# Sparse attention over a graph, with residual and layer norm: outputs, one-hots and part of a compare change engines

### What is the reference?

```python
# x (4096, 256) f32, adj (4096, 4096) int32 with about 2 ones in a row, W (256, 256) f32
Wh = x @ W.T
norms = norm(Wh, axis=1, keepdims=True)
sim = Wh @ Wh.T / (norms * norms.T + 1e-8)
mask = (adj > 0) | eye(4096)
alpha = softmax(where(mask, sim, -inf), axis=1)
out = layernorm(x + alpha @ Wh)      # eps 1e-5, no scale or offset
```

### What does the change do?

- The four output buffers `yo` and the four buffers `u` are gone. VectorE writes the sum with X into `X[:, t, :]` itself, ScalarE normalises it there with `Identity` and a bias (mean times -1 / standard deviation, a new small VectorE operation `shift`), and the store reads X.
- ScalarE compares 3072 columns of each tile (two parts of 1536), VectorE the last 1024. Since VectorE's result is plus or minus 0.5 where ScalarE's is plus or minus 1, the packing weights of those columns are doubled. An adjacency buffer is released, and a tile packed, when both parts are done.
- The one-hot `Oc` is built by GpSimd for tiles 0 to 13, and by VectorE from tile 14 on.
- The ring of gather buffers has eight places in place of six. GpSimd builds the one-hots ahead of the gathers of a slot. The slots of the stages stay, but for the output of even tiles, and for the variance.

```diff
-GR = 6
+GR = 8
+QA = 3072
+OC_V = 14
 # sync
-                    wait(sp, cmp_done, t - NA + 1)
+                    wait(sp, cmp_a, t - NA + 1)
+                    wait(sp, cmp_v, t - NA + 1)
                     sp.dma_start(adjb[:, t % NA, :], adj_t[:, t, :]).then_inc(adj_loaded[t % NA], 16)
...
-                    sp.dma_start(out_t[:, t, :], yo[:, t % NY, :]).then_inc(stored[t % NY], 16)
+                    sp.dma_start(out_t[:, t, :], X[:, t, :]).then_inc(stored, 16)
 # gpsimd
+                for t in [t for t in tiles(s, "spread") if t < OC_V]:
+                    ...
+                    pool.tensor_scalar(Oc[:, t % 2, :], row1_no[:], einf[:, t, E_ROW:E_ROW + 1], we[:, t, 2:3],
+                                       ALU.is_equal, ALU.mult).then_inc(o_ready, 1)
                 (the gathers)
-                    pool.tensor_scalar(Oc[:, t % 2, :], ...).then_inc(o_ready, 1)
-                    pool.tensor_scalar(yo[:, t % NY, :], u[:, t % 4, :], nm[:, t:t + 1], rstd[:, t:t + 1],
-                                       ALU.add, ALU.mult).then_inc(yo_ready, 1)
 # scalar
-                lo = h * N // 2
+                lo = h * QA // 2
...
-                part = act.activation(mask[:, t % 2, lo:lo + N // 2], adjb[:, t % NA, lo:lo + N // 2], ACT.Sign,
+                part = act.activation(mask[:, t % 2, lo:lo + QA // 2], adjb[:, t % NA, lo:lo + QA // 2], ACT.Sign,
                                       bias=neg_half[:, 0:1])
...
+                for t in tiles(s, "out"):
+                    wait(act, shift_s, t // 2 + 1)
+                    act.activation(X[:, t, :], X[:, t, :], ACT.Identity, scale=rstd[:, t:t + 1],
+                                   bias=nm[:, t:t + 1]).then_inc(yo_ready, 1)
 # vector
+            def compare(t):
+                wait(dve, adj_loaded[t % NA], 16 * (t // NA) + 16)
+                wait(dve, packed, t - 1)
+                dve.tensor_scalar(mask[:, t % 2, QA:N], adjb[:, t % NA, QA:N], 0.0, 0.5, ALU.is_gt, ALU.subtract).then_inc(cmp_v, 1)
+            def spread(t):
+                wait(dve, list_s, listed(batch_of[t], "einf"))
+                wait(dve, out_done, t - 1)
+                dve.tensor_scalar(Oc[:, t % 2, :], row1_no[:], einf[:, t, E_ROW:E_ROW + 1], we[:, t, 2:3],
+                                  ALU.is_equal, ALU.mult).then_inc(o_set, 1)
...
-                        wait(dve, yo_ready, t - 3)
-                        dve.scalar_tensor_tensor(out=u[:, t % 4, :], in0=X[:, t, :], scalar=out_ps[t % 2][:, D:D + 1],
+                    dve.scalar_tensor_tensor(out=X[:, t, :], in0=X[:, t, :], scalar=out_ps[t % 2][:, D:D + 1],
                                              in1=out_ps[t % 2][:, 0:D], op0=ALU.mult, op1=ALU.add).then_inc(u_s, 1)
...
-                        dve.tensor_scalar(nm[:, t - 1:t + 1], mv[:, t - 1:t + 1, 0], -1.0, None, ALU.mult).then_inc(var_s, 1)
+            def shift(t):
+                wait(dve, rstd_s, t // 2 + 1)
+                dve.scalar_tensor_tensor(out=nm[:, t:t + 2], in0=mv[:, t:t + 2, 0], scalar=-1.0, in1=rstd[:, t:t + 2],
+                                         op0=ALU.mult, op1=ALU.mult).then_inc(shift_s, 1)
 # vector, in a slot: compare(s) stands after the second dot product and the moments
                 products(1)
                 place(4)
                 moment(2)
+                if s < T:
+                    compare(s)
                 place(5)
                 products(2)
```

More of the change, by code:

```diff
@@ L36 @@
 NA = 4
-NY = 4
+QA = 3072
 NT = 4
-GR = 6
+GR = 8
+PACK, FIND = 1, 1
 BATCHES = [(t, 4) for t in range(0, 32, 4)]
 PROJ = [14, 6, 6, 6]
-PACK, FIND = 1, 1
-LIST, RANK, SELECT, GATHER = 2, 3, 4, 5
-PRODUCT, DOT, MASK, SPREAD, SUM, MOMENTS, VAR, OUT = 9, 10, 11, 12, 13, 14, 15, 17
+LIST, RANK, SELECT = 2, 3, 4
+PRODUCT, DOT, MASK, SPREAD, SUM, MOMENTS, VAR, SHIFT, OUT = 1, 2, 3, 4, 5, 6, 7, 8, 9
+OC_V = 14
+GATHERS = [t + 8 for t in range(32)]
 LIST_OPS = ["p0", "r1", "mn", "p1", "sm", "r2", "d0", "p2", "d1", "r3", "lt", "ovr", "v16", "v32", "ovk",
@@ L80, in gnn_layer, with tiles, pairs @@
             batch_of[t0 + j] = b
-    last_of = {t0 + nb - 1: b for b, (t0, nb) in enumerate(BATCHES)}
-    gather_slot = {t0 + j: t0 + nb - 1 + GATHER + j for t0, nb in BATCHES for j in range(nb)}
-    assert all(gather_slot[t] == t + 8 for t in range(T))
+    last = [t0 + nb - 1 for t0, nb in BATCHES]
+    list_slot = [t + LIST for t in last]
+    rank_slot = [t + RANK for t in last]
+    select_slot = [t + SELECT for t in last]
+    slot_of = {name: [0] * T for name in ("gather", "product", "dot", "mask", "spread", "sum", "moments", "var", "shift", "out")}
+    slot_of["gather"] = GATHERS
+    assert GATHERS == sorted(GATHERS) and all(GATHERS[t] > select_slot[batch_of[t]] for t in range(T))
+    for t in range(T):
+        own, odd = slot_of["gather"][t], slot_of["gather"][t | 1]
+        slot_of["product"][t] = own + PRODUCT
+        slot_of["dot"][t] = own + DOT
+        slot_of["mask"][t] = odd + MASK
+        slot_of["spread"][t] = max(own + SPREAD, odd + MASK)
+        slot_of["sum"][t] = slot_of["spread"][t] + SUM - SPREAD
+        slot_of["moments"][t] = slot_of["spread"][t] + MOMENTS - SPREAD
+    for t in range(T):
+        for name, d in (("var", VAR), ("shift", SHIFT)):
+            slot_of[name][t] = slot_of["moments"][t | 1] + d - MOMENTS
+        slot_of["out"][t] = max(slot_of["shift"][t], slot_of["moments"][t] + OUT - MOMENTS)
+    SLOTS = slot_of["out"][T - 1] + 1
+    def tiles(s, stage):
+        return [t for t in range(T) if slot_of[stage][t] == s]
+    def pairs(s, stage):
+        return [t - 1 for t in range(1, T, 2) if slot_of[stage][t] == s]
     def listed(b, op):
@@ L196, in gnn_layer @@
         adj_loaded = [sem(f"adj_loaded{i}") for i in range(NA)]
-        cmp_done = sem("cmp_done")
+        cmp_a = sem("cmp_a")
+        cmp_v = sem("cmp_v")
         packed = sem("packed")
@@ L212, in gnn_layer @@
         o_ready = sem("o_ready")
+        o_set = sem("o_set")
         out_done = sem("out_done")
@@ L220, in gnn_layer @@
         rstd_s = sem("rstd_s")
+        shift_s = sem("shift_s")
         yo_ready = sem("yo_ready")
-        stored = [sem(f"stored{i}") for i in range(NY)]
+        stored = sem("stored")
         flag_s = sem("flag_s")
@@ L238, in gnn_layer @@
         sm = sb("sm", [P, 4])
+        u_d = [xT[:, k, :] for k in range(2)]
+        y_d, x_d = [wsb[:, k, :] for k in range(2)]
         turn_ps, nrow_ps = pack_ps
@@ L303, in _ @@
                 if t < T:
-                    wait(sp, cmp_done, t - NA + 1)
+                    wait(sp, cmp_a, t - NA + 1)
+                    wait(sp, cmp_v, t - NA + 1)
                     sp.dma_start(adjb[:, t % NA, :], adj_t[:, t, :]).then_inc(adj_loaded[t % NA], 16)
-                t = tile_at(s, OUT)
-                if t is not None:
+                for t in tiles(s, "out"):
                     wait(sp, yo_ready, t + 1)
-                    sp.dma_start(out_t[:, t, :], yo[:, t % NY, :]).then_inc(stored[t % NY], 16)
-            for i in range(NY):
-                sp.wait_ge(stored[i], 16 * (T // NY))
+                    sp.dma_start(out_t[:, t, :], X[:, t, :]).then_inc(stored, 16)
+            sp.wait_ge(stored, 16 * T)
             with sp.If(overflowed(sp)):
@@ L380, in _ @@
             for s in range(SLOTS):
-                b = batch_at(s, RANK)
-                if b is not None:
+                for b in [b for b in range(NB) if rank_slot[b] == s]:
                     t0, nb = BATCHES[b]
@@ L385, in _ @@
                     pool.tensor_copy(info[:, b % 2, 0:nb, I_NORM], Wh[:, t0:t0 + nb, D + 1]).then_inc(norm_in, 1)
-                t = tile_at(s, 8)
-                if t is not None:
+                for t in [t for t in tiles(s, "spread") if t < OC_V]:
+                    wait(pool, exp_s, t // 2 + 1)
+                    wait(pool, list_s, listed(batch_of[t], "einf"))
+                    wait(pool, out_done, t - 1)
+                    pool.tensor_scalar(Oc[:, t % 2, :], row1_no[:], einf[:, t, E_ROW:E_ROW + 1], we[:, t, 2:3],
+                                       ALU.is_equal, ALU.mult).then_inc(o_ready, 1)
+                for t in tiles(s, "gather"):
                     g = t % GR
@@ L436, in project, with offsets, rows, select @@
                 last.then_inc(wh_done, 1)
+            def offsets(b):
+                nb = BATCHES[b][1]
+                wait(pe, list_s, listed(b, "rank"))
+                wait(pe, w_ready, 1)
+                pe.matmul(off_ps[:, 0:nb], tri[:], rank[:, 0:nb, KEYS - 1], start=True, stop=True).then_inc(off_done, 1)
+            def rows(b):
+                nb = BATCHES[b][1]
+                wait(pe, list_s, listed(b, "ge"))
+                pe.matmul(row_ps[:, 0:nb * P], ones_b[:], GE[:, 0:nb, :].rearrange("p j e -> p (j e)"),
+                          start=True, stop=True).then_inc(row_done, 1)
+            def select(b):
+                t0, nb = BATCHES[b]
+                wait(pe, list_s, listed(b, "R"))
```

(179 more changed lines are left out.)

87 lines of the change are left out of this document (8 added, 79 removed).

### What does the profiler show before the change?

The page is one execution under the profiler, slowest core; times in us unless marked ns, Lnnn a source line. Parts: engine busy times, 40 slices in busy tenths (PEclk is TensorE's granted clock), DMA queues, the critical chain, the costliest instruction groups (busy, mean ns, idle before and its releaser), DMA issues.

```text
span 282.0 us, 4415 instructions
## 1 busy us (share of the span) xinstructions
PE 202.6 (72%) x1142; PEld 163.0 (58%) x1150; DVE 170.3 (60%) x807; ACT 182.5 (65%) x316; POOL 162.3 (58%) x214
## 2 busy tenths in 40 slices
PE   1899999646571919896796796986869468476730
PEld 1688888534461717775585675875758356344520
DVE  4366566353262456684976965966956578536940
ACT  2048977998578077979779979897877123132510
POOL 7612111100068256868868877787884888888630
PEclk9999999998688686999999999899989959977995
DMA  7999999999999999999999999999841222222130
GB/s 178 351 433 432 424 426 425 431 425 432 432 424 417 420 417 410 395 411 413 420 391 409 415 424 425 410 419 419 354 145 44 78 71 81 82 69 80 65 113 7
DMA packets 23549, 88.96 MB, mean 315 GB/s; under 512 B 7335, under 2 KB 15968, under 8 KB 19425
## 3 DMA queue, kind: packets, MB, share of 16 engines
q1 hardware_dynamic: 13648, 75.76, 65.5%
q0 software_dynamic: 5760, 12.86, 13.1%
q10 hardware_dynamic: 4112, 0.02, 0.8%
HBM read 84.26 MB, written 8.42 MB: 329 GB/s over the span
## 4 chain that ended last, share of the span: by engine, by line
PE 28%; DMA 23%; issue 14%; ACT 11%; DVE 10%; POOL 10%; POOLq 1%; SPq 0%; DVEq 0%; ACTq 0%
PE out_ps L434 9%; ACT mask L567 8%; PE pack_ps L453 8%; DMA wh_rows<-Wh 7%; DMA adjb<-in_adj 7%; DMA G<-wh_rows,J 7%; POOL G L392 5%; PE a_ps L426 2%; DVE wsb L851 2%; DMA X<-in_x 2%; POOL yo L407 2%; POOL Oc L401 2%; PE info_bank L472 2%; PE out_ps L489 2%; PE a_ps L463 2%
## 5 line engine op out<-in xcount | busy, mean ns | idle before, releaser
L567 ACT ACTIVATE mask<-adjb,neg_half 128x2048 bf16<-128x2048 int32 x64 | 125.3, 1989 | 8.0 <-DMA adjb<-in_adj 4.1
L392 POOL DMA_INDIRECT G<-wh_rows,J x96 | 100.1, 1042 | 47.9 <-DVE J L817 21.0
L453 PE MATMUL pack_ps<-mask,bit_w 128*128 128x256 bf16 x512 | 70.2, 297 | 39.9 <-ACT mask L567 32.5
L453 PEld LDWEIGHTS pack_ps<-mask,bit_w 128*128 128x128 bf16 x512 | 52.7, 106 | 47.8 <-ACT mask L567 37.7
L851 DVE CUSTOM_DVE_ANT_0 wsb<-G,Wh 128x256 f32<-128x256 f32 x64 | 27.1, 425 | 19.3 <-DMA G<-wh_rows,J 19.1
L489 PE MATMUL out_ps<-G,dg 128*128 128x257 f32 x128 | 35.7, 404 | 0.0
L434 PE MATMUL out_ps<-WT,yo 128*128 128x256 f32 x128 | 35.2, 401 | 0.1
L882 DVE SCALAR_TENSOR_TENSOR u<-X,out_ps 128x256 f32<-128x256 f32 x32 | 15.3, 478 | 25.2 <-POOL yo L407 23.6
L584 ACT ACTIVATE dg<-ident,wm 128x128 f32<-128x128 f32 x64 | 22.0, 391 | 11.0 <-PE out_ps L491 6.6
L463 PE MATMUL a_ps<-Wh,R 128*128 128x256 f32 x64 | 21.8, 424 | 10.2 <-DVE dot L851 9.9
L401 POOL TENSOR_SCALAR Oc<-row_no,einf,we 128x128 f32<-128x128 f32 x32 | 26.7, 834 | 3.6 <-ACT we L604 2.4
(11 more groups left out here) (112 smaller groups left out, 284.0 us busy)
## 6 DMA issues: line engine op xcount, KB each, us to landing
adjb<-in_adj SPq DMA_DIRECT2D x32, 2048.0 KB, 15.7
wh_rows<-Wh POOLq DMA_DIRECT2D x8, 516.0 KB, 17.7
X<-in_x SPq DMA_DIRECT2D x4, 1024.0 KB, 10.5
out<-yo SPq DMA_DIRECT2D x32, 128.0 KB, 1.7
G<-wh_rows,J POOLq DMA_INDIRECT x96, 7.0
wsb<-in_L_gnn_W SPq DMA_DIRECT2D x1, 256.0 KB, 3.1
adj_d<-in_adj ACTq DMA_DIRECT2D x1, 16.0 KB, 12.0
```

The source lines that it names most:

```text
L392: pool.indirect_dma_start(out=G[:, g, c, :], out_offset=None, in_=wh_rows, in_offset=bass.IndirectOffsetOnAxis(ap=J[:, t, c:c + 1].bitcast ...
L453: pe.matmul(pack_ps[t % 2][:, 0:WORDS], bit_w[:, q, :], mask[:, t % 2, q * WORDS:q * WORDS + WORDS], start=q == 0, stop=False)
L567: part = act.activation(mask[:, t % 2, lo:lo + N // 2], adjb[:, t % NA, lo:lo + N // 2], ACT.Sign, bias=neg_half[:, 0:1])
```

### How long did it take before?

| | |
|---|---|
| time, median of 3 runs | 283.74 us (283.64 to 284.13) |
| the profiled execution | 283.82 us, span 282.0 us |
| TensorE busy | 202.6 us (72%) |
| ScalarE (ACT) busy | 182.5 us (65%), of it the compare 125.3 us |
| VectorE (DVE) busy | 170.3 us (60%) |
| GpSimd (POOL) busy | 162.3 us (58%), of it the gather issues 100.1 us |
| DMA | 88.96 MB, mean 315 GB/s |

### What happened to the run time?

The edit saved 4.2% of the run time.

| | time, median | runs | ratio to before (95% interval) |
|---|---|---|---|
| before | 283.69 us (282.46 to 284.13) | 4 | |
| changed | 271.38 us (270.91 to 271.63) | 4 | 0.9584 (0.9551 to 0.9617) |

The profiled execution of the changed kernel took 271.63 us, its span is 269.9 us: 12.1 us less than the span of before.

What follows compares the result with a forecast made beforehand. The prediction took the adjacency's load to set the pace until about 205 us, then GpSimd's in-order queue. It summed 283.7 - 10.4 (shorter gather slots) + 3 (given back) to about 276.3 us, 8 times in 10 between 270.5 and 282.5.

Steps and rivals of the forecast that it cites:

- The load bounds the kernel up to about 205 us and ends where it did: Until about 205 us the adjacency's load sets the pace; its bytes are unchanged, so it ends as before if buffers free in time.
- Behind it GpSimd's queue sets the pace; gathers alone need 4.0 us per tile in place of 5.3: After the load, GpSimd's in-order queue sets the pace; 1.36 us of work per tile, plus waits, leaves it.
- VectorE becomes the tight engine up to the last list: Up to the last list of gathers, VectorE's work grows from 4.0 to about 5.4 us per 5.45 us slot.
- VectorE's new compare costs 1.2 us, a one-hot 0.22 us: Prices of VectorE's added work: comparing 1024 columns 1.2 us, a one-hot, priced by another 128x128 operation, 0.22 us.
- ScalarE takes the outputs at about 0.4 us and stays below the slot: ScalarE loses a quarter of its compare, takes the outputs at about 0.4 us each, and stays below the slot.
- The give-back of 3 us: VectorE falling behind a little, and tail slots of about 4.3 us in place of 4.0, lose some 3 us.
- the ceiling of 10.4 us: Most that could be won after the load: eight remaining slots of gathers, each 1.3 us shorter.
- The way to the other side: VectorE's compare at 1.4 us or more delays buffers; some 20 slots grow 0.6 us; about 286 us; chance of slower 0.14.

### Why was the prediction right?

The measured gain is 12.3 us (283.69 to 271.38). Its main cause: before, GpSimd's in-order queue set the pace behind the last compare (215 us in both kernels). It carried the last eight tiles of gathers at about 5.3 us each, and its closing drain then kept the other engines waiting for 4.0 us. Two kinds of work left that queue. With the outputs moved from GpSimd to ScalarE, in place in X, and of the rest only the new order of small steps, the kernel took 276.5 us beside 282.7 us of before, 6.1 us less; in the traces the last gather ends 3.6 us earlier and the stretch behind the last output, where the drain stood, is 3.6 us shorter (the two traces lie 7.3 us apart). With all one-hots put back on GpSimd the changed kernel took 275.8 us, 4.4 us more. The split compare and the ring of eight brought nothing that these runs can tell: with the whole compare on ScalarE the kernel took 271.5 us, with a ring of six 271.45 us. The two parts make 10.5 us. The rest of the 12.3 us was not traced to an edit; 1.0 us of it is that the kernel before took 282.7 us, and not 283.69 us, beside these runs.

The prediction's sum was 283.7 - 10.4 + 3: eight slots of gathers, each shorter by 1.3 us, and some 3 us given back because VectorE gets tight. Its mechanism held. Its number lay 4.9 us too high, and the measured time is only 0.9 us above the lower end of the range (270.5 us). Most of that miss is a stage that the sum did not have, so it was the width of the range that took it in, not its reasoning.

- *The load bounds the kernel up to about 205 us and ends where it did.* Right. DMA is full to 200 us in both, and the last compare ends at 215.0 and 215.2 us. With the whole compare back on ScalarE it ends at 215.6 us.
- *Behind it GpSimd's queue sets the pace; gathers alone need 4.0 us per tile in place of 5.3.* Right. Before, GpSimd did not wait for indices after 217.3 us and spent about 5.3 us on a tile; in the changed kernel the last four tiles' issues took 15.7 us, 3.9 each. With the one-hots put back on GpSimd a tile takes 4.76 us and the kernel 275.8 us.
- *VectorE becomes the tight engine up to the last list.* Right in kind: GpSimd waited 11.9 us for indices in 208 to 260 us, and VectorE was busy for 16.6 of the 19 us from 215 to 234 us. The last indices came 4.4 us earlier than before, 18.5 us after the last compare in place of 23.1, while the row sums no longer wait for GpSimd's output (23.6 us of such waits over the whole span before, none after).
- *VectorE's new compare costs 1.2 us, a one-hot 0.22 us.* The terms were mis-sized in both directions: the compare took 0.70 us, the one-hot 0.37 to 0.39 us. I had priced the compare by the row of a two-input operation (512 columns, 0.69 us), which in the trace after takes about the same time as this one-input operation on twice the columns (0.687 and 0.701 us). The Trainium skill, "VectorE: DVE Perf Modes", section "The perf-mode tier table", gives `tensor_scalar` on fp32 data in SBUF a 2x rate and `tensor_tensor` 1x. These two rows agree with that ratio, though the compare reads int32, which the table doesn't list, and both write bf16. The sum of both prices was 1.42 us against at most 1.09 us measured, so VectorE had less to carry than assumed.
- *ScalarE takes the outputs at about 0.4 us and stays below the slot.* An output took 0.59 us. ScalarE had room all the same: over the whole span its compares stood idle 17.0 us for loads.
- *The give-back of 3 us.* It was too large by 1.2 us. Up to the last output the change won 8.6 us (273.2 to 264.6), so of the ceiling of 10.4 us 1.8 us were given back, not 3.
- *The term that was missing.* The sum held only slots of tiles and, without saying so, left the 8.8 us behind the last output as they were. 3.5 us of them went too: GpSimd's closing drain ends 8.6 us after its last work, stood behind the last output before (281.8 us, TensorE there at 277.8), and is hidden since GpSimd's last work is a gather (258.8 us). One operation of 0.10 us on GpSimd behind the last output of the changed kernel brought 3.8 us back (275.2 us). This and the smaller give-back are 4.7 of the 4.9 us between the predicted 276.3 us and the measured 271.4 us; the rest is the difference between spans of single executions and medians of times.
- *The way to the other side,* a compare of 1.4 us behind VectorE's waits that starves the load, did not come about: the compare took half of that, and the DMA share stayed at 1.00 to 1.02.

Not settled: how much of the 4.6 us by which the last indices come sooner after the last compare is due to taking away the buffers `u` alone. With the output back on GpSimd but in place in X they come 19.8 us after the last compare (18.5 in the changed kernel, 23.1 before), which speaks for most of it; but that kernel has VectorE's one-hots as well. No run isolates the new order (one-hots ahead of the gathers) and the new slots of the variance and the even outputs, which are in every kernel here but the one before; that putting the output back on GpSimd, with all of that kept, costs 6.1 us speaks against a large share of theirs. What the drain does in its 8.6 us no trace here shows.

### What carries over to other kernels?

When an in-order queue sets the pace at the end of a kernel, count what each tile needs of it, and ask for each piece whether an idle engine can take it; here an output of 0.55 us per tile was worth 6.1 us in all, about half of it because GpSimd's closing drain then starts earlier, and a one-hot of 0.81 us per tile 4.4 us, while moving a compare that hides behind a load was worth nothing that could be measured. Look also at who is waited for in a tile's chain through a free buffer: a buffer that the slow engine frees ties the fast one's whole queue to it (23.6 us of waits here). And read the last few microseconds of the trace, each engine's drain and arrival, as a stage of its own: which engine works last can be worth more than how long it works; one operation of 0.10 us on GpSimd behind the last output cost 3.8 us here.

### What did the runs show of the hardware?

- GpSimd's closing drain ended 8.6 us after its last output (before), 8.6 us after its last gather issue (changed), and 8.6 us after a last operation of 0.10 us. Where that last work was behind the last output or was the last output, the drain ended 3.2 to 4.0 us behind TensorE, the next engine to arrive (three kernels). ScalarE's and VectorE's drains took under 0.1 us.
- TensorE's branch past the slow path took 3.57 us (3.88 before), where ScalarE's and VectorE's took 0.05 and 0.07 us; with GpSimd hidden, that branch ends last. Why it takes so long no run here shows.
- The same one-hot of 128x128 took 0.81 to 0.87 us on GpSimd and 0.37 to 0.39 us on VectorE; the output of 128x256 took 0.55 us on GpSimd and 0.59 us on ScalarE, so what was won with it is its place and not its own speed.
